# A two-block attention and expert network: fallback moved into the main block, last sums on TensorE and VectorE, front rebuilt with packed means

## The diff under test

The third block is gone. Its contents stand in the main block behind the output code of each engine, under the same condition; the buffers it uses are reserved from there, and x, v and the gate are reloaded inside it. The verdict is made four tiles of experts later. Of the eight last additions VectorE takes pieces 0, 2 and 6 and TensorE the other five; GpSimd takes none. In the front the loads have six semaphores and another order; the statistics are taken batch by batch; ScalarE normalises batches 1 to 3; the means of squares are packed to 128 x 256 by two accumulated matmuls; the spread takes 32 rows of its operands for each matmul and stands before the next transposes; VectorE splits the last k; and the loops over the batches are unrolled.

```diff
         rest(nc, bank, locals(), sb, sem, a, out)
-        once_more(nc, bank, locals(), sb, sem, a, out)
...
-        rms = sb("rms", [P, CH], F32)
-        inv_rms = sb("inv_rms", [P, CH], F32)
+        rms = sb("rms", [P, CH // 2], F32)
+        inv_rms = sb("inv_rms", [P, CH // 2], F32)
...
-        head_mean = sb("head_mean", [P, 32], F32)
-        spread = sb("spread", [P, 2 * HALVES, P], F32)
+        head_mean = sb("head_mean", [P, 2, 2 * H], F32)
+        mean_host = sb("mean_host", [P, 2 * H], F32)
+        spread = sb("spread", [P, 2, P], F32)
...
-        loads = [(w_host[0][:], a["wq0"]), (w_host[1][:], a["wqr0"]), (w_host[2][:], a["wk0"]), (w_host[3][:], a["wkr0"]),
-                 (spread_host[:], a["spread"]), (w_v[:], a["wv0"]),
-                 (cos[:], channel_rows(a["cos"])), (sin[:], channel_rows(a["sin"])), (norm_w[:], channel_rows(a["norm_w"])),
-                 (bias[:], a["bias"].partition_broadcast(P))]
-        loads += [(head_mean[g * G * D:(g + 1) * G * D], a["head_mean"][g * G * D:(g + 1) * G * D].rearrange("(d j) m -> j d m", j=G))
-                  for g in range(HG)]
+        NQ = 2 * HALVES
+        spread_host = sb("spread_host", [P, 2, P], F32)
+        host_loads = [(w_host[0][:], a["wq0"]), (w_host[1][:], a["wqr0"]), (w_host[2][:], a["wk0"]), (w_host[3][:], a["wkr0"]),
+                      ]
+        spread_loads = [(spread_host[:, 0], a["spread"][0:2 * H, 0].unsqueeze(0).broadcast_to([NQ, 2 * H, P])),
+                      (spread_host[:, 1], a["spread"][H:3 * H, 1].unsqueeze(0).broadcast_to([NQ, 2 * H, P]))]
+        turn_loads = [(cos[:], channel_rows(a["cos"])), (sin[:], channel_rows(a["sin"]))]
+        mean_loads = [(mean_host[g * G * D:(g + 1) * G * D], a["head_mean"][g * G * D:(g + 1) * G * D].rearrange("(d j) m -> j d m", j=G))
+                      for g in range(HG)]
+        norm_loads = [(norm_w[:], channel_rows(a["norm_w"])), (bias[:], a["bias"].partition_broadcast(P))]
...
+                if b == 0:
+                    for dst, src in turn_loads:
+                        sp.dma_start(dst, src).then_inc(turn_loaded, 16)
+                if b == 1:
+                    for dst, src in mean_loads:
+                        sp.dma_start(dst, src).then_inc(mean_loaded, 16)
+                    for dst, src in norm_loads:
+                        sp.dma_start(dst, src).then_inc(norm_loaded, 16)
...
+            pool.wait_ge(mean_loaded, 16 * len(mean_loads))
+            nc.gpsimd.tensor_copy(head_mean[:, 0, :], mean_host[:])
+            nc.gpsimd.tensor_copy(head_mean[:, 1, 0:H], mean_host[:, H:2 * H])
+            nc.gpsimd.tensor_copy(head_mean[:, 1, H:2 * H], mean_host[:, 0:H]).then_inc(means_packed, 1)
+            for b in range(B):
                 for w in range(2):
                     for u in range(HALVES):
                         pool.wait_ge(turned, b * NQ + (HALVES * w + u + 1))
                         nc.gpsimd.tensor_tensor(roped[w][u][:], cos_x[w][u][:], sin_x[w][u][:],
                                                 ALU.add).then_inc(rope_done, 1)
-                for w in range(2):
+                for w in range(2 if b < B - 1 else 1):
...
-            for dst, src in loads:
-                sc.dma_start(dst, src).then_inc(w_loaded, 16)
+            for dst, src in host_loads:
+                sc.dma_start(dst, src).then_inc(host_loaded, 16)
+            sc.dma_start(w_v[:], a["wv0"]).then_inc(v_loaded, 16)
+            for dst, src in spread_loads:
+                sc.dma_start(dst, src).then_inc(spread_loaded, 16)
             sc.wait_ge(consts_ready, 1)
-            for n, tiles in enumerate((slice(0, TILES), slice(TILES, B * TILES))):
-                sc.wait_ge(var_ready, n + 1)
-                nc.scalar.activation(std[:, tiles], mv[:, tiles, 1], ACT.Sqrt, bias=eps_ln[:]).then_inc(std_ready, 1)
-                if n == 0:
-                    keep_transposed(sc, 0)
-                    sc.wait_ge(w_loaded, 16 * len(loads))
-                    for i, w in enumerate((w_x[0], w_xr[0], w_x[1], w_xr[1])):
-                        nc.scalar.copy(by_head(w[:]), from_host(w_host[i][:]))
-                    for m in range(2 * HALVES):
-                        ins = nc.scalar.copy(by_head(spread[:, m]), from_host(spread_host[:, m]))
-                    ins.then_inc(ordered, 1)
+            nc.scalar.activation(warm[:], eps_ln[:], ACT.Sqrt)
+            def root(b):
+                sc.wait_ge(var_ready, b + 1)
+                nc.scalar.activation(std[:], mv[:, :, 1], ACT.Sqrt, bias=eps_ln[:]).then_inc(std_ready, 1)
+            def normalise(b):
+                sc.wait_ge(shift_ready, b + 1)
+                for u in range(HALVES):
+                    for i in range(CT):
+                        t = u * CT + i
+                        ins = nc.scalar.activation(xn[u][:, i * P:(i + 1) * P], x_all[:, b * T + t * P:b * T + (t + 1) * P],
+                                                   ACT.Identity, scale=rstd[:, t:t + 1], bias=shift[:, t:t + 1])
+                    ins.then_inc(xn_ready, 1)
+            root(0)
+            sc.wait_ge(host_loaded, 16 * len(host_loads))
+            for i, w in enumerate((w_x[0], w_xr[0], w_x[1], w_xr[1])):
+                ins = nc.scalar.copy(by_head(w[:]), from_host(w_host[i][:]))
+            ins.then_inc(ordered, 1)
+            keep_transposed(sc, 0)
+            sc.wait_ge(spread_loaded, 16 * len(spread_loads))
+            for k in range(2):
+                ins = nc.scalar.copy(by_head(spread[:, k]), from_host(spread_host[:, k]))
+            ins.then_inc(ordered, 1)
...
-                nc.scalar.activation(rms[:], psM, ACT.Sqrt, bias=eps_rms[:]).then_inc(rms_done, 1)
+                nc.scalar.activation(rms[:], psM[:, 0:CH // 2], ACT.Sqrt, bias=eps_rms[:]).then_inc(rms_done, 1)
                 if more:
+                    root(b + 1)
+                    normalise(b + 1)
                     keep_transposed(sc, b + 1)
-            with sc.Fori(0, B - 1) as b:
-                batch(b, True)
-            batch(B - 1, False)
+            for b in range(B):
+                batch(b, b < B - 1)
...
+            def layernorm_stats(b):
+                dve.wait_ge(x_loaded[b], 16)
+                for t in range(TILES):
+                    ins = nc.vector.bn_stats(stats[:, t, :], x_all[:, b * T + t * P:b * T + (t + 1) * P])
                 ins.then_inc(stats_done, 1)
-                dve.wait_ge(stats_done, n)
-                for t in tiles:
+                dve.wait_ge(stats_done, b + 1)
+                for t in range(TILES):
                     ins = nc.vector.bn_aggr(mv[:, t, :], stats[:, t, :])
                 ins.then_inc(var_ready, 1)
-            def invert_deviation(n, tiles):
-                dve.wait_ge(std_ready, n)
...
-            def normalise(b):
+            def invert_deviation(b):
+                dve.wait_ge(std_ready, b + 1)
+                nc.vector.reciprocal(rstd[:], std[:]).then_inc(rstd_ready, 1)
+                dve.wait_ge(rstd_ready, b + 1)
+                nc.vector.scalar_tensor_tensor(shift[:], mv[:, :, 0], -1.0, rstd[:], ALU.mult, ALU.mult).then_inc(shift_ready, 1)
...
+            layernorm_stats(0)
+            invert_deviation(0)
+            normalise_first()
...
-            invert_deviation(1, slice(0, TILES))
-            normalise(0)
-            layernorm_stats(2, range(TILES, B * TILES))
-            invert_deviation(2, slice(TILES, B * TILES))
-            dve.wait_ge(w_loaded, 16 * len(loads))
+            dve.wait_ge(turn_loaded, 16 * len(turn_loads))
...
-                    normalise(b + 1)
+                    layernorm_stats(b + 1)
+                    invert_deviation(b + 1)
...
+                if not more:
+                    split_low(dve, nc.vector, b, 1, parts, normed, hi_done, lo_done, parts_stored)
+            for b in range(B):
+                batch(b, b < B - 1)
...
+                if b == 0:
+                    pe.wait_ge(v_loaded, 16)
                 for u in range(HALVES):
                     by_token(b, u, psT[u], w_v, v_ps)
+                if b == 0:
+                    pe.wait_ge(means_packed, 1)
                 for n in range(NQ):
                     pe.wait_ge(square_done, b * NQ + (n + 1))
-                    ins = nc.tensor.matmul(psM[32 * n:32 * n + 32, :], head_mean[:], square[n // HALVES][n % HALVES][:],
-                                           start=True, stop=True, tile_position=(0, 32 * n))
+                    for k in range(2):
+                        ins = nc.tensor.matmul(psM[32 * n:32 * n + 32, 0:CH // 2], head_mean[:, k, :],
+                                               square[n // HALVES][n % HALVES][:, k * (CH // 2):(k + 1) * (CH // 2)],
+                                               start=k == 0, stop=k == 1, tile_position=(0, 32 * n))
                 ins.then_inc(ms_ps, 1)
                 pe.wait_ge(ffn_ready, 1)
                 for u in range(HALVES):
```

(181 more changed lines are left out.)

144 lines of the change are left out of this document (17 added, 127 removed).

## The computation

```python
xn = _layernorm(x)                        # block 0
q, k, v = split(xn @ w_qkv.T)
q = _rmsnorm(_rope(q), q_norm_w)          # per head, over its 8 channels
k = _rmsnorm(_rope(k), k_norm_w)
s = causal_softmax(q @ k.T / sqrt(D)) @ v @ w_out.T
g = _silu(xn @ ternary(w).T * alpha + bias)
x = x + s * g
xn = _layernorm(x)                        # block 1
s = causal_softmax(q1 @ k1.T / sqrt(T)) @ v1 @ Wo.T + bo
y = sum over the top 2 of 8 experts of weight * ((up * silu(gate)) @ w2.T)
x = x + s * _silu(y)
```

## The kernel as it stood

| what | us |
|---|---|
| median of 3 runs | 822.63 (821.28 to 823.8) |
| the profiled execution, its own time | 823.71 |
| its span in the profile | 821.8 |
| PE busy | 708.7 (86%) |
| ACT busy | 628.5 (76%) |
| POOL busy | 380.7 (46%) |
| DVE busy | 339.2 (41%) |
| exponentials on ACT (L1573, 384 instructions) | 524.8 |
| ACT idle ahead of its first exponential table load, at 108.93 us | 7.19 |

### One profiled run, no edit

One profiled execution on the slowest core, in us unless ns is written; L12 is line 12 of the kernel. 1 busy time (PEld: TensorE's weight loads), 2 busy tenths in 40 slices (PEclk: granted clock), 3 DMA queues, 4 the chain that ended last, 5 costly groups with the idle time before them and its releaser, 6 DMA issues.

```text
span 821.8 us, 17443 instructions
## 1 busy us (share of the span) xinstructions
PE 708.7 (86%) x6144; PEld 353.7 (43%) x6144; DVE 339.2 (41%) x934; ACT 628.5 (76%) x664; POOL 380.7 (46%) x551
## 2 busy tenths in 40 slices
PE   1888758989999999999999988998888975999981
PEld 0444323333333433433343333333333365999960
DVE  5799800003422532442253257131131054677764
ACT  1322469999999999999999999999999943555621
POOL 2245543334322532432253233788888524566641
PEclk9999959999999999999999999999999998999996
DMA  7044333435236344523623322453463029232244
GB/s 190 0 153 154 128 147 110 161 119 156 80 130 198 121 133 139 153 79 131 191 88 111 119 65 61 130 160 121 138 194 97 25 69 275 61 95 77 81 181 137
DMA packets 67185, 101.84 MB, mean 124 GB/s; under 512 B 10257, under 2 KB 40722, under 8 KB 66976
## 3 DMA queue, kind: packets, MB, share of 16 engines
q1 hardware_dynamic: 60880, 90.48, 35.0%
q0 software_dynamic: 4352, 8.53, 3.1%
q10 hardware_dynamic: 1872, 1.79, 0.9%
HBM read 59.06 MB, written 42.22 MB: 123 GB/s over the span
## 4 chain that ended last, share of the span: by engine, by line
PE 38%; ACT 30%; issue 11%; DMA 2%; DVE 2%; SPq 2%; POOL 1%; POOLq 0%; ACTq 0%; DVEq 0%
ACT probs_a L1573 29%; PE psum L1785 13%; PE psum L1768 9%; PE psum L1268 6%; PE psum L1276 3%; PE psum L1814 1%; PE psum L1793 1%; PE psum L1803 1%; PE psum L1807 1%; DMA xs_a<-slots 1%; DVE probs_a L1244 1%; PE psum L1259 1%; PE psum L1799 1%; DMA den_a<-ctx 1%; POOL y L1148 1%
## 5 line engine op out<-in xcount | busy, mean ns | idle before, releaser
L1573 ACT ACTIVATE probs_a<-psum 128x1536 f32<-128x1536 f32 x384 | 524.8, 1563 | 23.8 <-PE psum L1768 23.6
L1515 POOL TENSOR_SCALAR_AFFINE_SELECT probs_a<-probs_a 128x512 f32<-128x512 f32 (+1 forms) x320 | 169.4, 555 | 279.3 <-ACT probs_a L1573 279.2
L1768 PE MATMUL psum<-q_op,k_op 32*128 32x512 f32 (+3 forms) x1536 | 187.3, 411 | 48.8 <-ACT probs_a L1573 38.9
L1785 PE MATMUL psum<-probs_a,v_hi 128*32 128x512 f32 (+3 forms) x2048 | 225.3, 523 | 0.8 <-ACT probs_a L1573 0.6
L1768 PEld LDWEIGHTS psum<-q_op,k_op 32*128 32x128 f32 x1536 | 94.6, 184 | 215.9 <-ACT probs_a L1573 168.6
L1598 DVE COPY ctx_out_a<-psum 128x512 f32<-128x512 f32 x32 | 22.1, 692 | 245.4 <-PE psum L1785 245.4
L1148 POOL DMA_INDIRECT y<-y_a,xs_a x72 | 73.4, 1019 | 56.6 <-ACT y_a L1184 26.3
L1785 PE MATMUL psum<-probs_a,v_lo 128*32 128x512 f32 (+3 forms) x1024 | 89.7, 445 | 1.1 <-POOL probs_a L1515 0.4
L1268 PE MATMUL psum<-xsT_a,w_up_a 128*128 128x128 f32 x576 | 79.7, 282 | 0.9 <-ACT xsT_a L1171 0.4
L1268 PEld LDWEIGHTS psum<-xsT_a,w_up_a 128*128 128x128 f32 x576 | 70.8, 193 | 4.9 <-issue 1.7
L1785 PEld LDWEIGHTS psum<-probs_a,v_hi 128*32 128x32 f32 x2048 | 47.5, 108 | 56.2 <-issue 36.6
(11 more groups left out here) (184 smaller groups left out, 654.1 us busy)
## 6 DMA issues: line engine op xcount, KB each, us to landing
q_op<-q_parts SPq DMA_DIRECT2D x64, 256.0 KB
k_op<-k_parts SPq DMA_DIRECT2D x128, 128.0 KB
slots<-empty_row SPq DMA_DIRECT2D x12, 396.0 KB, 3.4
xs_a<-slots SPq DMA_DIRECT2D x18, 264.0 KB, 3.1
ctx<-ctx_out_a SPq DMA_DIRECT2D x128, 36.0 KB
q_parts<-parts_q_f SPq DMA_DIRECT2D x8, 512.0 KB, 3.1
k_parts<-parts_k_f SPq DMA_DIRECT2D x8, 512.0 KB, 2.8
q_parts<-parts_q_a SPq DMA_DIRECT2D x16, 256.0 KB, 3.2
```

The costliest lines, as they stand in the source:

```text
L1515: ins = nc.gpsimd.affine_select(out=v, in_=v, compare_op=ALU.is_ge, fill=0.0, base=0, pattern=[[0, n], [1, P]], channel_multiplier=-1)
L1573: nc.scalar.activation(probs[:, at:at + EXP_BANKS], ps_s[n % SBUFS], ACT.Exp, scale=scale[n // (B * GC)]).then_inc(exp_done, 1)
L1768: ins = nc.tensor.matmul(ps_s[n % SBUFS][:, i, col:col + w], head(k_op[(bb * HG + g) % OPS], j, kt * P, P), head(q_op[(bb * HG + g) % OPS] ...
L1785: ins = nc.tensor.matmul(ps_o[32 * j:32 * j + 32, q0 - half * CH:q0 - half * CH + w], v[:, kt, j, :], probs[:, (G * s + j) % SLOTS, col:co ...
```

## Timing with the edit

Run time went down by 2.4%.

The changed kernel takes 803.38 us (median of 4 runs, 802.63 to 805.5) where the kernel before took 823.21 in the same runs: a ratio of 0.9763, with a 95% interval of 0.9732 to 0.9794. Ratios are estimated from all runs of both kernels and are not quite the quotients of the medians. The profiled execution took 803.36 us, its span is 801.6. The forecast was 801.5 us, 793 to 809.

A forecast was written before the change was run, and what follows sets the result against it. VectorE was taken to set the front's pace and to run back to back at the end. Front 16, last sums 1 and end 4.5 us sum to 21.5, rounded to 21 less: 801.5 us, 793 to 809 in 8 of 10.

The forecast's parts named there:

- The first batch starts 8.5 us earlier because the wait for all loads is split.: Front's start: weights and cosines wanted first, weights copied at about 10 us, first cosine product near 17.5 us, 8.5 us less.
- A middle batch loses 1.5 us, the halved reciprocal, and the rest is even.: Front, three batches: reciprocal of 3.34 us halved, normalising traded evenly for statistics and root wait; 1.5 us each, 4.5 together.
- The last batch gains 2 us, and 0.8 more from the low parts of k on VectorE.: Front's last batch: about 2 us from reciprocal, root and spread, plus 0.8 us from low parts of k on VectorE.
- The 16 us of the front arrive whole.: Behind the front: everything after it stands behind its barrier, so its 16 us should reach the total time whole.
- The last sums gain 1 us.: Last sums: two gating products of 1.76 us beside GpSimd's additions shorten, VectorE gains two additions of 0.7 us; 1 us less.
- The end gains 4.5 us.: From VectorE's last addition: block, barriers, verdict reading and jump now lie beside the store; 4.5 us less, least certain term.
- The slower case that was named: Front: statistics, ScalarE and transposes behind the spread outlast VectorE's work by 5 us a batch; 826 us, slower given 0.03.

## Looking back

### Why the prediction was right, and which of its steps were not

The forecast was 801.5 us and the kernel takes 803.38, 19.8 us less than before; its sum of 21.5 us was made of 16 in the front, 1 in the last sums and 4.5 at the end. The order of the terms and most of the mechanisms were right, but that the total is so near is in part luck: in the profiled execution the front brought 17.5 us, the last sums 0.3 and the end 4.8, and attention and the experts, for which nothing had been put down, took 2.3 back. The main cause is the front: with the new front alone in the old kernel the time was 807.92 us against 822.28, 14.4 us less, and the main block started 16.9 us earlier. The place of the fallback alone gave 2.7 us and the new last sums alone 2.1; the three add up to about 19 of the 19.8 us by the medians, and to 17 of 19.5 by the estimated ratios, which the intervals of the four allow.

- *The first batch starts 8.5 us earlier because the wait for all loads is split.* The size was right (26.19 us before, 17.08 after, 9.1 less), the reason only partly. With ScalarE waiting for all loads again, and everything else as changed, the first cosine product came at 21.02 us. The split wait is worth 3.9 us. 4.2 us are there because the last small load has landed at 15.1 us instead of 19.3, and 1.0 because the copies for the spread no longer stand ahead of the turn. Why the loads land earlier was not tried by itself. The traces suggest that it is less their order than who issues them: before, ScalarE issued all of them, until 11.2 us; now SyncE issues eight of them, and with the one wait put back the last of all is issued by 7.6 us and landed at 15.1.
- *A middle batch loses 1.5 us, the halved reciprocal, and the rest is even.* This term was mis-sized. The three batches became 6.3 us shorter instead of 4.5: the second and third by 1.8 us each, and the first by 2.6, of which 0.9 lie at its first turn, where the kernels scatter. With the means not packed the second and third batch took 19.95 us instead of 17.33, so packing is worth 2.6 us in each: 1.6 of reciprocal on VectorE, as forecast, and 0.94 of waiting for the spread. And the rest is not even: without packing these two batches are 0.8 us longer in the new front than in the old one (19.16). The transposes, 1.0 us of work that used to fill TensorE's wait for the reciprocal, now stand behind the spread. Unpacked, TensorE then idles 2.77 us (1.74 in the old front), and its clock was at half as the spread began (0.50 over the 6.2 us from there in the second batch), where the packed kernel idles 1.10 us and holds 1.00. That the move of the transposes is what costs the 0.8 us is read from these idle times; no run put them back alone. The step that failed named VectorE's work alone, where TensorE's idle time turns into slower matmuls that VectorE waits for.
- The eight matmuls of the spread, of 32 rows and 256 columns, took 1.15 us together, and the four of 128 rows and 512 columns of before, with as many columns in all, 3.70 us. The Trainium skill, page "TensorE: Matmul & The Clock Gate", section "Part 3: Packing small matmuls — row/col tiling", says that matmuls on different groups of 32 rows run at the same time in the array; this case's trace agrees, by a factor of 3.2. VectorE waits only for the first of them: its next product began 1.2 us behind the start of the spread before and after. What the shorter spread is worth was not tried by itself.
- *The last batch gains 2 us, and 0.8 more from the low parts of k on VectorE.* The stretch became 2.1 us shorter, so the second half brought nothing. With that work back on GpSimd the fourth batch, to the main block, took 22.38 us against 22.39, and the kernel 802.48 us. From the issue of the first of the last three stores, 1.5 MB together, to the main block it was 5.6 us in both kernels, and the DMA engines were full (a share of 1.02, 420 GB/s) for most of it. These transfers set the barrier, not the work ahead of the last of them. The 0.8 us failed because the step took the last store's issue for the end of the front.
- *The 16 us of the front arrive whole.* The main block starts 17.5 us earlier, but attention and the experts behind it took 1.2 us more each in the profiled execution. Over all eight kernels profiled the experts scatter from 128.9 to 131.6 us, with no order by what was changed. Attention took 551.9 to 553.6 us in the three kernels with the old front and 553.3 to 556.7 in the five with the new one. Part of that is the clock in its first 20 us (a mean of 0.63 or 0.64 in some kernels of either kind, 0.71 to 0.76 in the others), worth about 1.4 us of exponentials. What the remaining microsecond or more is stays open; no run isolated it.
- *The last sums gain 1 us.* In the changed kernel's trace only 0.3, but with the new sums alone 1.9, and 1.0 in the mean of the profiled executions (19.75 us in three kernels with the old sums, 18.73 in five with the new). GpSimd's interference is gone as forecast, but it had been counted too small: the forecast had two slowed gating products, and the trace of before has a residual addition of 1.64 us as well, 3.1 us of delay in all and not 2.2. Less 1.4 us for the two additions that VectorE took over, that is 1.7 us. What scatters is TensorE, which now has five pieces: where it had idled 2.3 to 2.4 us for the first y piece, its matmuls ran at half speed for about 3 us and the sums took 19.2 to 19.6 us, where it had idled 1.4 us, 18.0 to 18.5. The Trainium skill, on the page "GPSIMD Engine Reference", section "1. Specifications", says that GpSimd's SBUF interfaces are shared with VectorE and contended when an instruction of VectorE has two SBUF inputs. The trace of before agrees: two gating products and a residual addition, each with two such inputs, took 1.64 to 1.76 us where they began while an addition of GpSimd's was running, and 0.68 or 0.69 us alone. A residual addition that had begun just ahead of GpSimd's took 0.69 us beside it.
- *The end gains 4.5 us.* 4.8 in the trace, 5.1 with the fallback's place alone changed. The stretch was 9.9 to 11.0 us in three kernels with the third block and 5.8 to 7.0 in five without, 3.9 less in the mean. In both kernels the last store's bytes have moved about 2 us behind the last addition, so the gain lies behind them: 8.95 us before and 4.0 after. What of it is the barrier, the semaphores' release, the verdict's reading or the jump was not measured apart.

The slower case that was named, a chain through ScalarE and the transposes longer than VectorE's work, did not come true in the packed kernel: VectorE was busy 15.34 of a batch's 17.28 us. With the means not packed VectorE did wait, 1.14 us for the spread, but for TensorE at half its clock and not for ScalarE's rows, and a batch was 0.8 us longer than before and not 5.

### What to carry to other kernels

When a matmul waits for another engine, look at what filled TensorE's wait before moving it: an idle stretch can cost its own length once and then again in slower matmuls, and shortening the wait can give both back. Whether the second cost is in the time depends on whether anyone waits for those matmuls. At a barrier that waits for stores, shortening the work ahead of the last store brings nothing if the stores' transfers are already back to back. Code that almost never runs but must be jumped over was cheaper beside the last store, in the same block, than in a block behind it, here by 3.9 to 5.1 us, and a stretch of a few microseconds should be read in several executions before its cause is told.

### What the runs showed of the hardware

- TensorE's granted clock fell from full to half (2.4 to 1.2 GHz) after idle waits of 2.77 us in the second and third batch of the unpacked front, by the time that the matmuls went on, and after a wait of 2.78 us in its first batch 1.3 us after they had gone on (in its fourth, after 2.27 us, it was 0.9 us). It fell to half for about 3 us after 2.33 and 2.38 us ahead of the last sums. It held after 1.10 us in the packed front and after 1.38 to 1.76 us ahead of the last sums of the six other kernels. In the front before, it also held after waits of 1.75 and 2.18 us: the four matmuls of the spread took 3.70 us both times. The Trainium skill, page "TensorE: Matmul & The Clock Gate", section "What's actually happening", says that the clock has only these two states and is set by how busy TensorE has lately been; the rows agree, and a mean such as 0.65 is a stretch with both.
- The same start of the main block got one of two courses, whatever the front: a mean clock of 0.63 or 0.64 in the first 20 us, with 16.9 us of exponentials done, or of 0.71 to 0.76, with 17.9 to 18.9.
- VectorE's products and additions with two SBUF inputs took 1.63 to 1.76 us instead of 0.68 or 0.69 when they began during one of GpSimd's additions, three times in each of the three kernels with the old sums. Begun just before one (at 800.04 against 800.12 us, say), they took 0.69 us.
- VectorE's reciprocal goes by its columns: the same values took 3.34 us as 128 x 512 and 1.74 us packed as 128 x 256.
